# Softmax attention: layernorm inside by chunks, first projections into the score banks

**Trace summary.** One profiled execution on the slowest core, in us unless ns is written; L12 is line 12 of the kernel. 1 busy time (PEld: TensorE's weight loads), 2 busy tenths in 40 slices (PEclk: granted clock), 3 DMA queues, 4 the chain that ended last, 5 costly groups with the idle time before them and its releaser, 6 DMA issues. The chain is left out here.

```text
span 1440.5 us, 28052 instructions
## 1 busy us (share of the span) xinstructions
PE 1240.3 (86%) x9088; PEld 908.8 (63%) x9088; DVE 1016.9 (71%) x2104; ACT 848.4 (59%) x1640; POOL 598.3 (42%) x593
## 2 busy tenths in 40 slices
PE   3776389787999995789999999999999986999998
PEld 2633345475677773566666666676666664677776
DVE  4745768667799996566666666666666655699997
ACT  2434235254777783465666666666666663687775
POOL 1224443143344431554445454555555523154441
PEclk9978679888999997899999999999999998999999
DMA  4000000000233320000000000000000000133322
GB/s 158 1 0 1 0 2 2 1 1 8 107 111 115 115 97 23 4 3 5 5 1 7 0 7 0 7 0 5 2 5 2 2 3 1 67 113 117 109 109 66
DMA packets 18487, 49.88 MB, mean 35 GB/s; under 512 B 2514, under 2 KB 9042, under 8 KB 14418
## 3 DMA queue, kind: packets, MB, share of 16 engines
q1 hardware_dynamic: 18420, 49.01, 9.8%
HBM read 47.67 MB, written 1.33 MB: 34 GB/s over the span
## 5 line engine op out<-in xcount | busy, mean ns | idle before, releaser
L1236 ACT ACTIVATE layer_prob<-layer_score,layer_neg_max 128x1024 f32<-128x1024 f32 (+7 forms) x256 | 189.0, 742 | 210.4 <-DVE layer_neg_max L1298 148.9
L1074 POOL TENSOR_TENSOR layer_prob<-layer_prob,layer_inverse 128x1024 f32<-128x1024 f32 (+7 forms) x128 | 146.9, 1148 | 299.7 <-DVE layer_inverse L1307 299.7
L1212 DVE COPY layer_probT<-layer_turned 128x384 f32<-128x384 f32 (+1 forms) x192 | 93.0, 484 | 172.6 <-PE layer_turned L1148 172.6
L1148 PE MATMUL layer_turned<-ident,layer_prob 128*128 128x128 f32 x1152 | 177.2, 282 | 35.3 <-ACT layer_probT L1217 32.3
L1675 ACT ACTIVATE layer_h<-layer_up,raw 128x512 f32<-128x512 f32 x272 | 184.3, 681 | 33.0 <-PE layer_up L1561 22.7
L1705 DVE TENSOR_TENSOR layer_gated<-layer_h,layer_gate 128x512 f32<-128x512 f32 x210 | 174.0, 839 | 14.2 <-DMA layer_gate<-layer_gate_rows 10.1
L1148 PEld LDWEIGHTS layer_turned<-ident,layer_prob 128*128 128x128 f32 x1152 | 125.7, 141 | 78.6 <-ACT layer_probT L1217 39.1
L1715 DVE TENSOR_TENSOR layer_h_lo<-layer_gated,layer_h_hi 128x512 fp32r<-128x512 f32 x210 | 171.1, 815 | 0.0
L1653 ACT ACTIVATE layer_h_hi<-layer_gated 128x512 fp32r<-128x512 f32 x210 | 131.8, 629 | 56.6 <-DVE layer_gated L1705 53.5
L1129 PE MATMUL layer_score<-layer_k,layer_q 64*128 64x512 f32 (+3 forms) x768 | 160.9, 524 | 2.5 <-ACT layer_prob L1236 2.4
L1166 PE MATMUL layer_out<-layer_probT,layer_v 128*64 128x128 f32 x2304 | 154.0, 278 | 9.6 <-ACT layer_probT L1217 5.2
(11 more groups left out here) (240 smaller groups left out, 2453.8 us busy)
## 6 DMA issues: line engine op xcount, KB each, us to landing
layer_gate<-layer_gate_rows SPq DMA_DIRECT2D x30, 1024.0 KB, 4.6
raw<-in_experts SPq DMA_DIRECT2D x34, 257.0 KB, 2.7
rope<-in_rope SPq DMA_DIRECT2D x1, 2048.0 KB, 8.3
layer_w_in<-in_attn_in SPq DMA_DIRECT2D x8, 128.0 KB, 2.0
out<-x SPq DMA_DIRECT2D x1, 1024.0 KB, 5.1
layer_w_in<-in_attn_in SPq DMA_DIRECT2D x8, 64.0 KB, 1.7
layer_w_out<-in_attn_out SPq DMA_DIRECT2D x8, 64.0 KB, 1.7
maa_w<-in_maa_w SPq DMA_DIRECT2D x1, 320.0 KB, 7.9
```

What stands on the lines that cost most here:

```text
L1074: pool.tensor_tensor(row, row, inverse[:, n, 1:2].to_broadcast([P, P * (STEPS[n][1] + 1)]), ALU.mult).then_inc(scaled[1], 1)
L1148: mm = pe.transpose(turned[:, z % 2, P * (kb - lo):P * (kb - lo) + P], prob[:, n % NPROB, head, P * kb:P * kb + P], s.ident[:, :])
L1236: act.activation(prob[:, n % NPROB, head, 0:P * (i + 1)], score[:, at:at + P * (i + 1)], ACT.Exp, bias=neg_max[:, n, head:head + 1], accum ...
```

**Starting point.**

| what | value |
|---|---|
| time, median of 3 runs | 1443.08 us (1442.78 to 1447.5) |
| profiled execution's own time | 1442.23 us |
| its span in the trace | 1440.5 us, mean granted TensorE clock 0.948 |
| busy share of PE / DVE / ACT / POOL | 86% / 71% / 59% / 42% |
| layernorm phase before the attention: first statistics | at 552.65 us |
| first scores of the attention | at 584.33 us |

**Computes.**

```python
def _L1_attn_ref(x, W_qkv, W_o):          # x is the layer-normed input
    qkv = jnp.einsum('bsm,qhdm->bqhsd', x, W_qkv)
    cos, sin = _rope_tables(S, rope_dim, x.dtype)
    qk = qkv[:, :2, :, :, :rope_dim]
    qkv = qkv.at[:, :2, :, :, :rope_dim].set(qk * cos + _rotate_half(qk) * sin)
    Q, K, V = (qkv[:, 0], qkv[:, 1], qkv[:, 2])
    scores = jnp.einsum('bhqd,bhkd->bhqk', Q, K)
    scores = jnp.where(causal, -jnp.inf, scores) / sqrt(DK)
    attn = jax.nn.softmax(scores, axis=-1)
    out = jnp.einsum('bhqk,bhkd->bhqd', attn, V)
    return jnp.einsum('bsh,dh->bsd', out.transpose(0, 2, 1, 3).reshape(B, S, H * DK), W_o)
```

**Patch.** The layernorm phase ahead of the attention goes away, and the attention takes its own statistics and scaling by chunks of four tiles; the inverse root is a power on GpSimd. TensorE turns two chunks into the two transpose banks; ScalarE rounds the high part straight from PSUM, VectorE takes the low part from PSUM, and ScalarE keeps the copy in xT afterwards. The four first projections go to the four score banks instead of one shared bank; two of them are finished by GpSimd, two by VectorE. The second batch's two chunks are scaled before the first step, but turned, rounded and split inside it, as is the second value projection. ScalarE loads the table of the exponential at the start of the block. The order of the units in the loop changes to key, key, query, query, and the counts of the semaphores with it.

```diff
-    UNITS = [(kk, kind) for kk in range(2) for kind in range(2)]
-    NU, NV = len(UNITS), 2
+    UNITS = [(0, 1), (1, 1), (1, 0), (0, 0)]
+    NU, NV, ON_POOL = len(UNITS), 2, 2
...
+            def invert_std(c):
+
+                at = slice(TPC * c, TPC * c + TPC)
+                pool.wait_ge(moments_done, TPC * (c + 1))
+                pool.tensor_scalar(var_eps[:, at], moments[:, at, 1], LN_EPS, None, ALU.add).then_inc(var_done, 1)
+                pool.wait_ge(var_done, c + 2)
+                pool.tensor_tensor(rstd[:, at], var_eps[:, at], power[:, :], ALU.pow).then_inc(rstd_done, 1)
...
+            invert_std(0)
+            invert_std(1)
             split_qk(0)
+            invert_std(2)
+            invert_std(3)
             pool.wait_ge(s.tables_loaded, 16)
-            for u in range(NU):
-                rope(0, 0, u, u)
+            for u in range(ON_POOL):
+                rope(0, 0, u, None)
...
+                bank = projected[:, :]
                 if kind == "rope":
+                    if isinstance(half, int) and half == 0:
+                        bank = score[:, 512 * number:512 * number + 512]
                     kk, which = UNITS[number]
                     if isinstance(half, int) and half < 2:
                         pe.wait_ge(x_split, 2 * b + kk + 1)
                     for number, (w, x) in enumerate(((w_hi, x_hi), (w_hi, x_lo), (w_lo, x_hi))):
-                        mm = pe.matmul(projected[:, :], w[:, which, :], x[:, 2 * b + kk, :], start=(number == 0),
+                        mm = pe.matmul(bank, w[:, which, :], x[:, 2 * b + kk, :], start=(number == 0),
                                        stop=(number == 2))
                     mm.then_inc(proj_done, 1)
                 else:
+                    if isinstance(half, int) and half < 2:
+                        pe.wait_ge(xT_done, 2 * b + number + 1)
...
+                first = isinstance(p, int) and p == 0 and b == 0
+                if first and n == 0:
+                    pe.wait_ge(first_swapped, NU)
+                    pe.wait_ge(rope_done, ON_POOL)
+                    pe.wait_ge(first_roped, 1)
+                elif first and n == 1:
+                    pe.wait_ge(first_roped, 2)
+                elif n % PHASE < 2 and not first:
+                    pe.wait_ge(rope_done, on_pool(p * 2 + b, NU - 2 + n % PHASE))
...
             def turn(p, n, of_head):
+                if isinstance(p, int) and p == 0 and n == 0:
+                    pe.wait_ge(xT_done, NC)
...
+            def turn_input(c):
+                if c >= 2:
+                    pe.wait_ge(xT_done, c - 1)
+                for t in tiles(c):
+                    pe.wait_ge(normed_done, t + 1)
+                    mm = pe.transpose(turned[:, c % 2, P * (t % TPC):P * (t % TPC) + P], s.normed[:, t, :], s.ident[:, :])
+                mm.then_inc(x_turned, 1)
+
+            turn_input(0)
+            turn_input(1)
             for u in range(NU):
-                project(0, 0, "rope", u, u, 0)
-            for g in range(NV):
-                project(0, 0, "v", g, NU + g, 0)
+                project(0, 0, "rope", u, None, 0)
+            project(0, 0, "v", 0, None, 0)
 
             def steps(p, before):
                 for n in iterations(p):
                     if p is not None:
                         scores(p, n)
+                    if isinstance(p, int) and p == 0 and n == 0:
+                        project(0, 0, "v", 1, 1, 0)
+                        turn_input(2)
+                        turn_input(3)
...
-            for c in range(NC):
-                copy(x_hi[:, c, :], token_chunk(s.xT, c)).then_inc(x_rounded, 1)
-            for g in range(NV):
-                copy_v(0, 0, g)
+            def round_input(c):
+                act.wait_ge(x_turned, c + 1)
+                copy(x_hi[:, c, :], turned[:, c % 2, :]).then_inc(x_rounded, 1)
+
+            def keep_input(c):
+                act.wait_ge(x_split, c + 1)
+                copy(token_chunk(s.xT, c), turned[:, c % 2, :]).then_inc(xT_done, 1)
+
+            act.activation(spare[:, :], s.ident[:, 0:1], ACT.Exp)
+            round_input(0)
+            round_input(1)
+            keep_input(0)
+            keep_input(1)
+            copy_v(0, 0, 0)
+            copy_v(0, 0, 1)
...
+                    opening = isinstance(p, int) and p == 0 and n == 0
                     if p is not None:
                         exp(p, n, 0)
                         if not large(n):
                             exp(p, n, 1)
+                    if opening:
+                        round_input(2)
                     if large(n):
                         copy_quad(act, copy, turns, m_turn, evens[:1])
                     if p is not None and large(n):
                         exp(p, n, 1)
+                    if opening:
+                        keep_input(2)
+                        round_input(3)
+                        keep_input(3)
...
             def low_input(c):
                 dve.wait_ge(x_rounded, c + 1)
-                dve.tensor_tensor(x_lo[:, c, :], token_chunk(s.xT, c), x_hi[:, c, :].bitcast(F32), ALU.subtract).then_inc(x_split, 1)
-
+                dve.tensor_tensor(x_lo[:, c, :], turned[:, c % 2, :], x_hi[:, c, :].bitcast(F32), ALU.subtract).then_inc(x_split, 1)
+
+            def x_stats(c):
+                for t in tiles(c):
+                    dve.bn_stats(stats[:, t, :], s.x[:, t, :]).then_inc(stats_done, 1)
+                for t in tiles(c):
+                    dve.wait_ge(stats_done, t + 1)
+                    dve.bn_aggr(moments[:, t, :], stats[:, t, :]).then_inc(moments_done, 1)
+
+            def norm(c):
+                dve.wait_ge(rstd_done, c + 1)
+                for t in tiles(c):
+                    dve.tensor_scalar(s.normed[:, t, :], s.x[:, t, :], moments[:, t, 0:1], rstd[:, t:t + 1],
+                                      ALU.subtract, ALU.mult).then_inc(normed_done, 1)
+
+            def first_parts(u):
+
+                if u < ON_POOL:
+                    return by_cos[:, u, :], by_sin[:, u, :]
+                return probT[:, u - ON_POOL, 0, 0:512], probT[:, u - ON_POOL, 1, 0:512]
+
+            def first_swap(u):
+                kk, kind = UNITS[u]
+                with_cos, with_sin = first_parts(u)
+                bank = score[:, 512 * u:512 * u + 512]
+                dve.wait_ge(proj_done, u + 1)
+                dve.tensor_tensor(with_cos, bank, s.rope[:, 2 * kind, 512 * kk:512 * kk + 512], ALU.mult)
+                dve.stream_shuffle(with_sin, bank, HALVES_SWAPPED).then_inc(first_swapped, 1)
+
+            def first_rope(u):
+                kk, kind = UNITS[u]
+                at = slice(512 * kk, 512 * kk + 512)
+                with_cos, with_sin = first_parts(u)
+                dve.wait_ge(first_swapped, u + 1)
+                dve.tensor_tensor(with_sin, with_sin, s.rope[:, 2 * kind + 1, at], ALU.mult).then_inc(first_step, 1)
+                dve.wait_ge(first_step, u - ON_POOL + 1)
+                dve.tensor_tensor((q, k)[kind][:, 0, at], with_cos, with_sin, ALU.add).then_inc(first_roped, 1)
+
+            x_stats(0)
+            x_stats(1)
+            x_stats(2)
+            norm(0)
+            norm(1)
+            low_input(0)
+            x_stats(3)
+            low_input(1)
             dve.wait_ge(s.tables_loaded, 16)
             for u in range(NU):
-                if u < 2:
-                    low_input(u)
-                rope(0, u)
-            for c in range(2, NC):
-                low_input(c)
+                first_swap(u)
+            first_rope(2)
+            norm(2)
+            norm(3)
 
...
+                    if isinstance(p, int) and p == 0 and n == 0:
+                        first_rope(3)
+                        low_input(2)
+                        low_input(3)
...
-NORMED_APART = (1, 4)
+NORMED_APART = (1,)
```

More of the change, by code:

```diff
@@ L934, in softmax_attention_phase @@
         x_hi, x_lo = sb("x_hi", [P, NC, 512], F32R), sb("x_lo", [P, NC, 512], F32R)
+        stats, moments = sb("stats", [P, NT, 6]), sb("moments", [P, NT, 2])
+        var_eps, rstd, power, spare = sb("var_eps", [P, NT]), sb("rstd", [P, NT]), sb("power", [P, TPC]), sb("spare", [P, 1])
         q, k = sb("q", [P, B, T]), sb("k", [P, B, T])
@@ L949, in softmax_attention_phase @@
         rope_step, rope_done = sem("rope_step"), sem("rope_done")
+        stats_done, moments_done, var_done, rstd_done = sem("stats_done"), sem("moments_done"), sem("var_done"), sem("rstd_done")
+        normed_done, x_turned, xT_done = sem("normed_done"), sem("x_turned"), sem("xT_done")
+        first_swapped, first_step, first_roped = sem("first_swapped"), sem("first_step"), sem("first_roped")
         score_done, max_done, exp_done = sem("score_done"), sem("max_done"), sem("exp_done")
@@ L968, in jobs_before, with tiles, on_pool @@
         def jobs_before(p, n):
-            return p * N + (NJ - 2 + n) if not (isinstance(p, int) and p == 0 and n < PHASE) else NJ + n
```

(34 more changed lines are left out.)

**After the run.** New time over old: 0.9913, so faster.

The kernel after takes 1432.53 us, the median of four runs (1431.76 to 1433.24); the kernel before took 1443.76 us beside it. The ratio is 0.9913, with a 95% interval from 0.9894 to 0.9932: faster by 0.9%, some 11 us. The profiled execution took 1432.45 us, with a span of 1430.7 us.

A forecast was written before the change was run, and what follows sets the result against it. The prediction took the attention's serial opening, carried mostly by VectorE after the change, as the bound: 15.2 us won there, 4.7 us given back in the first step, net 10.5 us, so 1443.1 - 10.5 = 1432.6 us, range 1427.5 to 1437.0 us.

The forecast's parts named there:

- The sum of VectorE's work: In the attention's opening, VectorE's statistics, scaling, low parts and ten 512-column passes were to add up to 14.8 us.
- 1.7 us of waits: In the opening, estimated waits for the turned chunks and the projections, beside VectorE's 14.8 us.
- The give-back: In the first step, second value projection, ScalarE's copy and four VectorE passes (2.8 us) were to cost 4.7 us in all.
- The other side: After the opening, TensorE's clock stays near 0.53 through 29.4 us, costing 13 us: 1445 us; chance of slower 0.03.

**Why the prediction was right.**

The forecast was 1432.6 us and the kernel took 1432.5. The mechanism was right: the opening is a serial stretch, VectorE's passes carry the new one, and part of the gain is given back in the first step. That the two numbers agree within 0.1 us is luck. The attention became 11.44 us shorter where 10.5 had been forecast, and in the profiled execution the code around it, which did not change, took 1.64 us longer.

**Main cause.** The attention used to open with a serial stretch of 31.7 us, from the layernorm's first statistics to the first scores, that nothing overlapped. The change cuts it to 16.8 us and lengthens the first step by 3.6 us; of the 11.44 us by which the attention became shorter, 11.30 are there at the second step's first exponential. The two halves of the change share it. With the projections put back through one bank, 4.1 us of it were lost (4.0 over the whole attention); with the layernorm put back into its own phase, 6.7 us at that point (8.5 over the whole attention, in an execution that lost another 1.8 us behind it). Neither run has a half alone: both keep the smaller parts of the change, the second value projection moved into the first step and two units (query or key projections) finished by VectorE, and for these no run was made. The rows of the two kernels divide the 14.88 us of the opening so: 7.30 us because the first projection starts earlier, 5.17 us because the four units follow each other faster, and 2.41 us in the rest, most of it behind the fourth unit.

**How the layernorm's half works.** The first projection starts 7.1 us after the first statistics instead of 14.4, because it needs two chunks scaled and turned and one of them split, not four chunks behind a barrier. A part of that is the weights', not the layernorm's. In the kernel before VectorE had the first low part done at 564.75 us, but TensorE waited until 567.06 for GpSimd's split of the weights, whose load was issued only at 563.29 us, with the attention's block. In the kernel after, load and split run beside the statistics and are over at 559.03 us, before the first projection at 560.63. By these rows that is some 2.2 of the 7.3 us, an estimate; no run loads the weights early and leaves the layernorm where it was.

**How the banks' half works.** With one bank the four projections were 3.1 us apart, each waiting for VectorE to read the one before; with four banks they are 1.3 to 1.6 us apart, which is VectorE's own two passes (0.69 and 0.73 us). From the first to the fourth cosine pass that is 4.12 us instead of 9.29. TensorE's projections run at the same low clock in both kernels (0.63 us for 512 columns), so the clock is not what was gained.

**Behind the fourth unit.** From the fourth cosine pass to the first scores there are 3.84 us instead of 6.29. In the kernel before both value projections (2.05 us each) stood there one after the other, and the scores came at 584.33 us, right behind the second, although GpSimd's last sum was done at 582.74. In the kernel after only one stands ahead of the scores, beside VectorE's passes.

**The sum of VectorE's work.** The forecast added VectorE's passes to 14.8 us and put 1.7 us of waits beside them, 16.5 us in all; 16.80 were measured. That the total is so close is luck in part, as two errors nearly cancel: VectorE was idle for 0.5 us only, and its own work took 16.3 (0.3 of it already the second batch's scaling). Scaling eight tiles took 3.23 us where 2.1 had been priced (the other eight, later and with GpSimd idle, took 2.13), and the last sum 1.64 us where 0.69 had been priced. Both ran while GpSimd worked on passes of its own: the split of the weights beside the scaling, a sum beside the sum.

**The give-back.** It was put at 4.7 us and measured 3.58. Of the forecast, 2.8 us were four VectorE passes ahead of the second step's scores, and the other 1.9 the second value projection and its copy. The rows give three parts. From the first scores to VectorE's maxima there are 3.62 us instead of 3.01, at a granted clock of 0.57 instead of 0.69: 0.61 us that the forecast did not have. TensorE had been idle for 2.8 us ahead of these scores, where in the kernel before it came straight from the value projection. From the maxima to the first exponential there are 1.60 us instead of 1.25: 0.35 us for ScalarE's copy, and nothing for the value projection itself, which ran beside the maxima. From there to the second step's first exponential there are 5.05 us instead of 2.43, 2.62 us for VectorE's passes and the projection that waits for them; three of the four passes stand there, and the fourth comes behind the scores. With the second batch's input left out this last part took 3.31 us and the other two 3.63 and 1.60: so 1.73 us of the give-back are the second batch's input and 0.88 the last unit's two passes.

**The other side.** The danger named was that TensorE's clock would stay low for the next 29 us and cost 13 us. It stayed somewhat lower: besides the 0.61 us in the first scores, the granted clock was 0.83 in the 19.4 us behind the second step's exponential, where the kernel before had 0.91, and 1.00 in both kernels from some 20 us behind it on. Behind that exponential it ate nothing that shows: the rest of the attention took 620.1 us against 620.2 before.

**The order of the units** was taken to be worth nothing in the loop. Put alone into the kernel before, it changed the time by a ratio of 1.0006 (0.9990 to 1.0022).

**What to carry to other kernels.**

A stretch that nothing overlaps can be priced by adding up the passes of the engine that will carry it once the barriers and shared buffers are gone; here that sum stood within 0.3 us of what was measured, though only because passes that GpSimd slowed made up for waits that did not come. Look also at what else sits behind the barrier: here it was the load and split of the weights, for which the first projection waited last. Buffers of a later stage that lie idle at the start (here the score banks) are free double buffers for the opening. What is moved out of the opening is not free where it lands: look at which engine's queue it enters ahead of the next critical instruction.

**What the runs showed of the hardware.**

VectorE and GpSimd held each other up in two places, both on SBUF operands. The same sum of 128x512 fp32 took VectorE 1.64 us while GpSimd's sum ran from 567.81 to 569.52 us, and 0.69 us with the projections put back through one bank, where GpSimd was done before it. VectorE's sum ended 0.55 us after GpSimd's, near its own length alone, as if it had waited for the end of the other; GpSimd's pass took 1.71 us where others of its kind took 1.27 to 1.28. Of the eight scaling passes of 128x128 that took 3.23 us together, six took 0.31 to 0.34 us; the other two took 0.91 and 0.88 us, ran beside GpSimd's two passes that split the weights (0.72 and 0.73 us) and ended 0.08 us after each of them. Not every overlap costs: beside GpSimd's power passes of 128x4 the scaling kept its 0.31 to 0.34 us, and beside VectorE's passes that read the score banks in PSUM GpSimd kept its 1.27 to 1.28. The Trainium skill, "SBUF — State Buffer", section "Who interferes with whom", calls the port pair that the two engines share "an exclusive lock"; these rows agree with it.

A table load is 1.28 us of ScalarE's time whether or not anything waits for it. It was hidden behind the statistics in the kernel after, and with the layernorm apart again it pushed the roundings back, from 10.67 to 12.06 us after the first statistics. The Trainium skill, "ScalarE: Activation LUTs", section "What ACT_TABLE_LOAD costs", gives about 1283 ns for the load, which agrees, and about 1380 ns more for draining the engine; here the next instruction stood 1.29 us after the load began, on an engine that had been idle before it, so no such drain shows here.
